# DLRM tower: another order of TensorE's work behind the lookups, and another split of the last tile's copies

**Profiler page.** How to read it: one execution, slowest core, us unless ns; L and a number is a source line. 1 busy time by engine, 2 the same in 40 slices (tenths; PEclk the granted TensorE clock), 3 DMA queues, 4 the chain that set the end, 5 groups by cost and what they waited for, 6 DMA issues and landing times.

```text
span 107.3 us, 3489 instructions
## 1 busy us (share of the span) xinstructions
PE 97.2 (91%) x1502; PEld 76.7 (71%) x1502; DVE 69.8 (65%) x141; ACT 57.9 (54%) x88; POOL 66.8 (62%) x73
## 2 busy tenths in 40 slices
PE   4999999989999999999797597799999689997992
PEld 4663468858544888889585576699978568986991
DVE  3599999999999999999959442054210072227323
ACT  5296988987996799879975240214222050223120
POOL 2677777777777777787778777777777771000000
PEclk9999999999999999999999999999999999999999
DMA  1999937983852789899422222222222121000000
GB/s 21 279 235 355 350 75 237 379 310 114 302 151 49 173 300 365 220 224 300 120 77 53 50 55 53 50 70 55 52 55 55 49 53 50 6 0 6 6 0 1
DMA packets 7703, 14.37 MB, mean 134 GB/s; under 512 B 2934, under 2 KB 3446, under 8 KB 7688
## 3 DMA queue, kind: packets, MB, share of 16 engines
q1 hardware_dynamic: 5576, 9.82, 29.2%
q0 software_dynamic: 2112, 4.33, 14.7%
HBM read 14.14 MB, written 0.00 MB: 132 GB/s over the span
## 4 chain that ended last, share of the span: by engine, by line
PE 36%; POOL 35%; issue 15%; DMA 6%; DVE 4%; ACT 1%; DVEq 0%; POOLq 0%; ACTq 0%
POOL rows L335 35%; PE psH L438 9%; PE psG L515 8%; PE psA L465 5%; DMA rows<-table_dram,idx 4%; PE psT L363 3%; DMA idx<-ids_dram 2%; PE psG L477 2%; PE psA L489 2%; PE psH L428 1%; PE psH L412 1%; DVE featT L652 1%; DVE turned L636 1%; PE psG L412 1%; PE psH L413 1%
## 5 line engine op out<-in xcount | busy, mean ns | idle before, releaser
L335 POOL DMA_INDIRECT rows<-table_dram,idx x50 | 50.9, 1019 | 16.7 <-issue 14.9
L694 DVE TENSOR_SCALAR hots<-spread,row_no 128x513 fp32r<-128x513 int32 x42 | 28.0, 736 | 0.0
L390 PE MATMUL psG<-hots,high 128*128 128x512 f32 x48 | 19.3, 403 | 0.0
L391 PE MATMUL psG<-hots,low 128*128 128x512 f32 x48 | 18.9, 394 | 0.0
L341 POOL DMA_INDIRECT rows<-table_dram,last_idx x16 | 15.1, 944 | 4.9 <-issue 4.9
L515 PE MATMUL psG<-cols 128*27 128x27 f32 x1024 | 13.4, 192 | 4.2 <-issue 3.8
L515 PEld LDWEIGHTS psG<-cols 128*27 128x27 f32 x1024 | 10.9, 104 | 7.3 <-issue 6.0
L386 PE MATMUL psG<-hots,small 128*128 128x512 f32 x32 | 15.9, 655 | 0.0
L770 ACT COPY cols<-psT 128x512 f32<-128x512 f32 (+1 forms) x15 | 8.3, 562 | 10.5 <-PE psT L363 10.4
L636 DVE STREAM_TRANSPOSE turned<-psG 128x864 f32<-128x864 f32 x4 | 4.3, 1083 | 14.1 <-PE psG L515 14.1
L386 PEld LDWEIGHTS psG<-hots,small 128*128 128x128 f32 x32 | 6.8, 217 | 7.9 <-issue 6.3
(11 more groups left out here) (88 smaller groups left out, 119.5 us busy)
## 6 DMA issues: line engine op xcount, KB each, us to landing
small<-smalls_dram SPq DMA_DIRECT2D x10, 512.0 KB, 5.2
spread<-onehot_ids_dram SPq DMA_DIRECT2D x10, 261.0 KB, 4.7
w<-w_dram SPq DMA_DIRECT2D x2, 512.0 KB
rows<-table_dram,idx POOLq DMA_INDIRECT x50
small<-smalls_dram SPq DMA_DIRECT2D x2, 256.0 KB, 3.5
rows<-table_dram,last_idx POOLq DMA_INDIRECT x16, 2.5
w<-w_dram SPq DMA_DIRECT2D x1, 222.0 KB
idx<-ids_dram SPq DMA_DIRECT2D x1, 54.0 KB, 2.1
```

Of the source, the lines that this page charges most:

```text
L335: pool.indirect_dma_start(rows[:, t % ROW_TILES, s, :], None, table, bass.IndirectOffsetOnAxis(ap=idx[:, t, f:f + 1], axis=0), element_off ...
L390: nc.tensor.matmul(ps_lookup(i), high[:, s, c, :], chosen, start=(c == 0), stop=False)
L391: last = nc.tensor.matmul(ps_lookup(i), low[:, s, c, :], chosen, start=False, stop=(c == n - 1))
L694: nc.vector.tensor_scalar(hot(i, c)[:, 0, 0:WIDE], ids_of(i), row_of(row_no, i, c), None, ALU.is_equal).then_inc(hot_made_dve, 1)
```

**Timings so far.**

| what | value |
|---|---|
| time, median of 3 runs | 108.44 us (108.11 to 108.6) |
| profiled execution: its time, its span | 109.16 us, 107.3 us |
| PE (TensorE matmul) busy | 97.2 us, 91% of the span |
| DVE (VectorE) busy | 69.8 us, 65% |
| POOL (GpSimd) busy | 66.8 us, 62% |
| ACT (ScalarE) busy | 57.9 us, 54% |
| the chain that ended last | PE 36%, POOL 35%, issue 15%, DMA 6%, DVE 4%, ACT 1% |

**Computes.**

```python
def reference(dense_ctx, ids, tbl_0, ..., tbl_26, W_top1, b_top1, W_top2, b_top2, W_top3):
    # dense_ctx (512, 16), ids (512, 27), tables (1000 to 125000, 128), all fp32 but the ids
    e = jnp.stack([tbl_0[ids[:, 0]], ..., tbl_26[ids[:, 26]]], axis=1)     # (512, 27, 128)
    dot = jnp.einsum('bnd,bmd->bnm', e, e)                                 # Gram matrix of each row of the batch
    z = dot.reshape(512, 27 * 27)[:, [i * 27 + j for j in range(1, 27) for i in range(j)]]   # 351 pairs
    h = jnp.concatenate([z, dense_ctx], axis=1)                            # (512, 367)
    h = jnp.maximum(h @ W_top1 + b_top1, 0.0)                              # (512, 512)
    h = jnp.maximum(h @ W_top2 + b_top2, 0.0)                              # (512, 256)
    return h @ W_top3                                                      # (512, 1)
```

**Modification.** TensorE's list behind the lookups is put in another order: Gram products come in portions of 4 to 8 rows (`first`, `end` count blocks of four products), with halves of lookups, transposes and layers between them. In the last tile, the last group is transposed in two halves into two banks, copied by VectorE and ScalarE; the block transposes are made in three pieces, the first of which holds all that ScalarE packs (it reads pairs along rows, `row_pairs`, where the others read them down columns); the first feature block is transposed and multiplied ahead of the other two; ScalarE copies the first and the third feature block and VectorE the second; and layer 3 of the tile before comes ahead of layer 1. The lookup of half a table uses another PSUM bank, and one output of layer 2 too. VectorE's and ScalarE's lists follow.

```diff
@@ PSUM places
         def h2_ps(t, u):
+            if t == LAST - 1 and u == 1:
+                return psH[:, 0, :]
...
             if i == ALSO:
-                return psG[0][:, 0, 0:BATCH // 2]
+                return psA[:, 0:BATCH // 2]
...
@@ TensorE
+            def turn_last_group():
+                t, g = LAST, MIX
+                q = t * NG + g
+                pe.wait_ge(gathered_last[g - 1], 16 * MIX)
...
+                for i in range(GROUP):
+                    last = nc.tensor.transpose(psT[(q + i // 2) % 2][:, i, :], rows[:, t % ROW_TILES, (g - 1) * MIX + i, :],
+                                               ident[:, :])
+                    if i == 1:
+                        last.then_inc(front_turned, 1)
+                last.then_inc(group_turned, 1)
...
-            def layer1_last():
+            def turn_last_feat(c):
                 t = LAST
+                pe.wait_ge(packed_act, t + 1)
+                if c > 0:
+                    pe.wait_ge(packed_dve, t + 1)
+                nc.tensor.transpose(feat_ps(t, c), feat[:, t, c * P:(c + 1) * P], ident[:, :]).then_inc(feat_turned, 1)
+
+            def open_layer1(units):
+                t = LAST
+                pe.wait_ge(feat_kept_act, 1)
+                for u in units:
...
+            def close_layer1():
...
@@ TensorE's list
             for i in range(NFULL, NHOT):
                 lookup_half(i, 0)
+            turn_group(1, 3)
+            turn_group(1, 4)
             gram_products(0, 0, 8)
-            turn_group(1, 3)
-            gram_products(0, 8, 12)
-            turn_group(1, 4)
             lookup_half(NFULL, 1)
+            gram_products(0, 8, 16)
+            lookup_half(NFULL + 1, 1)
+            gram_products(0, 16, 24)
             turn_group(2, 0)
-            gram_products(0, 12, EACH)
-            lookup_half(NFULL + 1, 1)
-            gram_products(1, 0, 14)
+            gram_products(0, 24, EACH)
+            gram_products(1, 0, 8)
+            lookup_half(ALSO, 1)
+            turn_group(2, 1)
             pe.wait_ge(pads_set, 1)
             pe.wait_ge(dense_in, 16)
             turn_feat(0)
-            gram_products(1, 14, 20)
+            gram_products(1, 8, 12)
             pe.wait_ge(w1_in, 48)
             layer1(0, (0,))
-            turn_group(2, 1)
-            gram_products(1, 20, 26)
+            gram_products(1, 12, 16)
             layer1(0, (1,))
-            gram_products(1, 26, EACH)
-            layer1(0, (2, 3))
-            lookup_half(ALSO, 1)
+            gram_products(1, 16, 20)
+            layer1(0, (2,))
+            gram_products(1, 20, 24)
+            layer1(0, (3,))
+            gram_products(1, 24, EACH)
             turn_group(2, 2)
             pe.wait_ge(w2_in, 48)
-            layer2(0, (0,))
+            layer2(0, (0, 1))
+            layer3(0)
             turn_feat(1)
-            layer2(0, (1,))
-            layer1(1, (0, 1))
             turn_group(2, 3)
-            layer3(0)
+            layer1(1, (0,))
+            gram_products(2, 0, 4)
+            layer1(1, (1,))
+            gram_products(2, 4, 8)
             layer1(1, (2,))
-            gram_products(2, 0, 6)
+            gram_products(2, 8, 12)
             layer1(1, (3,))
-            gram_products(2, 6, 14)
+            gram_products(2, 12, 18)
+            turn_group(3, 1)
+            gram_products(2, 18, 24)
             layer2(1, (0,))
-            gram_products(2, 14, EACH)
+            gram_products(2, 24, EACH)
             layer2(1, (1,))
-            turn_group(3, 1)
+            gram_products(3, 0, 8)
+            turn_group(3, 2)
             layer3(1)
+            gram_products(3, 8, 16)
             turn_feat(2)
-            gram_products(3, 0, 8)
             layer1(2, (0, 1))
-            turn_group(3, 2)
+            turn_group(3, 3)
             layer1(2, (2, 3))
-            gram_products(3, 8, 16)
-            turn_group(3, 3)
             layer2(2, (0,))
-            turn_group(3, 4)
+            turn_last_group()
             gram_products(3, 16, 24)
             gram_products(3, 24, EACH)
             layer2(2, (1,))
-            turn_feat(3)
-            layer1_last()
+            turn_last_feat(0)
+            layer3(2)
+            open_layer1((0, 1))
+            turn_last_feat(1)
+            turn_last_feat(2)
+            open_layer1((2, 3))
+            close_layer1()
             layer2_last()
-            layer3(2)
             layer3(3)
...
@@ VectorE
+            def turn_last_blocks():
...
+                some = TABLES - REACH
+                nc.vector.transpose(turned[:, 0:some, :].rearrange("p m n -> p (m n)"), blocks(t, some)
+                                    ).then_inc(blocks_turned, 1)
+                nc.vector.transpose(turned[:, some + 1:TABLES, :].rearrange("p m n -> p (m n)"),
+                                    blocks(t, TABLES, some + 1)).then_inc(blocks_turned, 1)
+                nc.vector.transpose(turned[:, TABLES:TABLES + REACH, :].rearrange("p m n -> p (m n)"),
+                                    blocks(t, REACH)).then_inc(blocks_turned, 1)
...
@@ ScalarE's list
             split_high(ALSO)
+            keep_halves(1)
+            make_also()
             keep_group(10)
-            make_also()
             pack_pairs(0)
-            keep_halves(1)
+            keep_also()
             keep_group(11)
+            keep_h1(0)
             pack_pairs(1)
-            keep_h1(0)
-            keep_also()
             act.wait_ge(w2_in, 48)
-            keep_h2(0)
+            keep_h2(0, (0, 1))
             keep_group(13)
             keep_h1(1)
-            keep_h2(1)
+            keep_group(16)
             pack_pairs(2)
-            keep_group(16)
+            keep_h2(1, (0, 1))
             keep_h1(2)
             keep_group(18)
+            keep_h2(2, (0,))
+            keep_back()
             pack_pairs(3)
-            keep_h2(2)
+            keep_h2(2, (1,))
+            keep_last_feat(0)
+            keep_last_feat(2)
             keep_h1(3)
-            keep_h2(3)
+            keep_h2(3, (0,))
```

More of the change, by code:

```diff
@@ L192, in dlrm_tower @@
         group_turned = sem("group_turned")
+        front_turned = sem("front_turned")
+        back_kept = sem("back_kept")
+        feat_kept_act = sem("feat_kept_act")
         group_kept_dve = sem("group_kept_dve")
@@ L364, in turn_group @@
                 last.then_inc(group_turned, 1)
+            def turn_last_group():
+                t, g = LAST, MIX
+                q = t * NG + g
+                pe.wait_ge(gathered_last[g - 1], 16 * MIX)
+                pe.wait_ge(group_kept_dve, moved(by_dve, q))
+                pe.wait_ge(group_kept_act, moved(by_act, q))
+                for i in range(GROUP):
[4 more added lines that the diff above has]
+                last.then_inc(group_turned, 1)
             def lookup(i):
@@ L400, in lookup_half @@
                 if i == ALSO:
-                    pe.wait_ge(blocks_turned, 2)
+                    pe.wait_ge(halves_kept, 1)
                 for c in range(n):
@@ L418, in turn_feat @@
                 pe.wait_ge(packed_act, t + 1)
-                if t < LAST:
-                    pe.wait_ge(packed_dve, t + 1)
+                pe.wait_ge(packed_dve, t + 1)
                 if t == 0:
                     pe.wait_ge(halves_kept, 2)
-                if 0 < t < LAST:
+                else:
                     pe.wait_ge(h1_kept, U1 * t)
                 for c in range(KC):
-                    if t == LAST and c == 1:
-                        pe.wait_ge(packed_dve, t + 1)
                     nc.tensor.transpose(feat_ps(t, c), feat[:, t, c * P:(c + 1) * P], ident[:, :]
@@ L440, in layer1 @@
                     last.then_inc(h1_done, 1)
-            def layer1_last():
+            def turn_last_feat(c):
                 t = LAST
-                pe.wait_ge(feat_kept, KC * t + 1)
-                for u in range(U1):
+                pe.wait_ge(packed_act, t + 1)
+                if c > 0:
+                    pe.wait_ge(packed_dve, t + 1)
+                nc.tensor.transpose(feat_ps(t, c), feat[:, t, c * P:(c + 1) * P], ident[:, :]).then_inc(feat_turned, 1)
[3 more added lines that the diff above has]
+                for u in units:
                     if u == U1 - 1:
@@ L448, in layer1_last @@
                     nc.tensor.matmul(h1_ps(t, u), w1[:, 0, u * P:(u + 1) * P], featT[:, 0, :], start=True, stop=False)
+            def close_layer1():
+                t = LAST
                 for u in range(U1):
                     for c in range(1, KC):
-                        if u == 0:
-                            pe.wait_ge(feat_kept, KC * t + c + 1)
+                        if u == 0 and c == 1:
+                            pe.wait_ge(feat_kept, KC * t + 1)
+                        if u == 0 and c == KC - 1:
+                            pe.wait_ge(feat_kept_act, 2)
                         k = P if c < KC - 1 else KLAST
@@ L460, in layer2 @@
```

(59 more changed lines are left out.)

**Forecast.** TensorE was taken to bound the kernel behind the lookups. The order gives 3.0 us (2.8 for gaps, less 0.5 for new waits, plus about 0.7 at the lookups), the tail 1.2: 108.44 - 3.0 - 1.2 = 104.2 us, range 102.8 to 106.2.

**Effect.** Change in run time: +1.9%.

| what | before | after |
|---|---|---|
| time, median | 108.52 us (108.11 to 109.78, 4 runs) | 110.47 us (110.01 to 110.85, 4 runs) |
| profiled execution: its time, its span | 109.16 us, 107.3 us | 110.36 us, 108.6 us |
| PE busy | 97.2 us, 91% | 97.7 us, 90% |
| start of the last group's transposes | 95.11 us | 96.72 us |
| from there to the end of the span | 12.2 us | 11.9 us |

The ratio of the times is 1.0191, with a 95% interval from 1.0133 to 1.0249: the kernel became 1.9% slower, some 2.0 us, where 4.2 us less had been forecast.

A forecast was written before the change was run, and what follows sets the result against it.

The forecast's parts named there:

- The gaps: TensorE's four unexplained stands before Gram products, 3.1 us: instructions too slow for long tiny runs; shorter runs save some 2.8 us.
- the strongest way to the other side: Gaps limit instructions in all and stay, waits behind copies add 1.5 us, tail returns 1.0: 108.9 us; no separate chance.
- The layers' waits: Layer 3 behind layer 2 (first tile), layers 1 and 2 behind copies (third): 1.5 us, 1.0 in idle slots; 0.5 lost.
- The halved lookups: Less waiting by TensorE while the halves of tables are looked up: about 0.7 us gained.
- The tail: End of the last tile: early packing and first feature block, early layer 3, halved last-group copy; 1.2 us gained together.
- The halved copy of the last group: In the tail, copying the last gathered group in two halves gives 0.3 us.
- Layer 3 of the third tile: In the tail, this layer, 0.60 us by its row, moves ahead into a wait: 0.4 us gained.
- The early packing and the first feature block: In the tail, ScalarE packs half a microsecond earlier, first block leaves the path, three feature copies shrink to about one: 0.5 us.

**Why the prediction was wrong.**

**The main cause.** The new order made TensorE stand, at the head of its list, in front of results that other engines were still making: its waits behind copies and gathers grew by 3.1 us, more than the 2.1 us of gaps that the order took away. With 8 rows of Gram products put back ahead of two transposes that waited for gathers, the changed kernel went from 110.47 to 108.43 us; with ready work put into the waits of the layers on their copies it took 107.01 us; with both, 105.86 us, 2.6 us faster than the kernel before. Small portions, the changed tail and all other edits stayed in these kernels, so the slowdown is in where in the list the waits stand.

**The gaps: right.** The prediction took the 3.1 us in which TensorE stood in front of Gram products for instructions that come too slowly for long runs of tiny products, and expected smaller portions to take 2.8 us of them away. After the change they were 1.0 us, so 2.1 us went. In the kernel with both orders mended none of them is left: the only 0.7 us of that kind end 0.1 us after a ScalarE copy that the products need. That the gaps are a limit on instructions in all, and stay, was the strongest way to the other side; it fell, since gaps shrank with the waits. That they are instructions which come too slowly is borne out by the trace, as the last section shows; that the length of a run decides is not: in the changed kernel a run of 128 matmuls (two portions back to back, from 61.36 us) had no gap, and the portion of 64 that had one of 0.61 us, at 85.53 us, has none in the kernel with both orders mended.

**The layers' waits: mis-sized, the first step that failed.** The prediction counted 1.5 us of new waits straight behind copies, and let 1.0 us of this fall into time that was idle anyway: 0.5 us net. Measured, layers, and the Gram products of the last tile behind a copied group, waited 0.72 us before (0.28 + 0.19 + 0.25, behind the lookups) and 3.40 us after: 2.7 us net. The three waits that the prediction had counted took 0.77, 0.75 and 0.86 us, 2.4 us in place of 1.5; in each of them nothing ready stood in between, and the wait was a copy or activation of 0.56 to 0.62 us and the way there and back. Three more, of 0.46, 0.31 and 0.25 us, were not in its count. Of the 1.0 us that was to fall into idle time only the 0.7 us of old waits was there: TensorE was the bound, with a backlog up to the last group (its rows lay there some 5.5 us), and filling 2.0 us of these waits, upon which the last 1.0 us of gaps went too, made the kernel 3.5 us faster.

**The halved lookups: the wrong sign, the second step that failed.** Less waiting by 0.7 us was forecast there. The new list put the transposes of two gathered groups ahead of the Gram products that had stood in front of them; those rows had not landed, and TensorE waited 0.75 and 0.87 us. Before, it waited 0.73 us in this place for ScalarE's copy, and 0.50 us for a gather later. So waiting there rose by 0.4 us, from 1.23 to 1.62. With the Gram products put back in front, both waits for gathers went and the 0.73 us returned.

**The ledger.** From the group transposes ahead of the halved lookups to the last group's, the stage grew from 47.89 to 49.99 us. By TensorE's waits, gaps gave back 2.1, layers took 2.7 and gathers and the ScalarE copy 0.4 us: 1.0 us more, 0.8 by the sum of idle time. The other 1.3 us are TensorE's busy time, 42.4 to 43.8 us for as many matmuls, for which the prediction's sum had no term: the third step that failed. Some 0.6 us of it are layer 1's 72 products (10.0 to 10.6 us), which the new list cuts into more pieces: from its start to the start of the next entry a run of 12 took 1.36 to 1.44 us, and a run of 6 took 0.87. What the rest is, no run separates.

**The tail: mis-sized, a quarter of what was forecast.** From the last group's transposes to the end it took 12.2 us before and 11.9 after: 0.3 us instead of 1.2. The halved copy of the last group gave about what was expected: to VectorE's first block transposes 2.17 us before and 1.93 after, which is nearly all of the 0.3 us. Layer 3 of the third tile was to move into a wait and give 0.4 us; but it already stood in one, at 104.42 us, while ScalarE and VectorE made the last activations (from 104.36 us), and without it the last layer waits 0.29 us. The early packing and the first feature block were to give 0.5 us; but TensorE does layer 3 and half of the block's products first, and so the transposes of the last two blocks started 0.5 us after their features were packed. With the tail's changes alone the kernel before took 108.17 us (ratio 0.9952, 0.9898 to 1.0007): no loss, and no clear gain.

The Trainium skill (Perfetto Trace Analysis, section Identifying Performance Opportunities) advises to find the gaps of the most-contended engine and the semaphores that hold it up, and says that interleaving stages with different limits may help. This case agrees with the first half: with 2.0 us of the waits found in this way filled, the kernel was 3.5 us faster. It does not test the second: TensorE was the busiest engine before and after (91% and 90%), and what the change interleaved was TensorE's own work.

**What to carry to other kernels.**

On an engine that works its list in order and has a backlog, price a new order by walking the list once with the producers' times beside it: each entry that stood right behind the copy that feeds it cost that copy and the way there and back (0.75 to 0.86 us here), and idle time elsewhere paid for none of it. Put an entry that is ready between a product and its consumer, and let nothing that waits for a transfer stand ahead of work that is ready. Before moving work "into a wait", look whether it fills one where it is. Where gaps that nothing explains remain, look whether they lie a multiple of 256 instructions apart, as here.

**What the runs showed of the hardware.**

- The gaps in front of Gram products come at every 256th TensorE instruction or a multiple of it. Three that follow each other in the kernel before:

```profile
60.59 0.32 PE L515 MATMUL psG<-cols 128*27 128x27 f32 x18 [1.11 <-issue]
...
64.69 0.34 PE L515 MATMUL psG<-cols 128*27 128x27 f32 x18 [0.44 <-issue]
...
68.93 0.21 PE L515 MATMUL psG<-cols 128*27 128x27 f32 x1 [0.75 <-issue]
```

From the first to the second TensorE makes 128 matmuls, each with its load of weights: 256 instructions. Counted with its semaphore instructions, all eleven gaps of this kind in the kernel before, the changed kernel, the one with Gram products put back and the one with the changed tail alone lie on this step, to within one instruction. The page of the kernel before has a DMA queue for instructions (packets, MB, share of 16 engines):

```profile
q8 instruction: 12, 0.20, 0.8%
```

That is 16 KB a packet. By the trace's DMA records such packets landed at 59.11, 63.18, 67.61 and 84.34 us in the kernel before, and the four gaps end 1.3 to 1.5 us after these, at 60.59, 64.69, 68.93 and 85.66 us; in the changed kernel they landed at 55.95 and 84.05 us, and the gaps end 1.6 and 1.5 us later. So the gaps read as waits for the next 256 instructions; no run varied the fetch by itself.
- The Trainium skill (Runtime: NRT & Kernel Launch, section Instruction fetch mechanics) says that the fetch of instructions costs little and is mostly hidden. This case's trace differs where matmuls are tiny: the four gaps of the kernel before, each behind such a packet, come to 3.1 us. At the other steps of 256 instructions behind 56 us it shows no gap of this kind.
- "Issue" in front of an instruction can be a wait all the same: 0.73 us of it, in four of the kernels, end 0.1 us after a ScalarE copy that the Gram products need.
